# Two stacks of windowed attention on one core: inverse roots by logarithm, exponential and a Newton step, one-instruction rotation, keys and normalisation on other engines

## The chip, the core and the metric

The kernel runs on one core of one Trainium2 chip. A core has five engines, each with a queue of its own that it works off strictly in order: PE (TensorE, the matrix multiplier), DVE (VectorE), ACT (ScalarE), POOL (GpSimd) and SP (SyncE, which only issues DMAs here). They meet through semaphores: an instruction may wait until a count is reached, and everything behind it on the same engine waits with it. The metric is the device time of one execution in microseconds (us). Before the change three runs took 6517.31, 6517.33 and 6531.7 us; the median is 6517.33 us.

## What is computed

One sequence of 2048 tokens of width 128 goes through a recurrent block, a stack of six layers, a block of full attention, and the same stack of six layers again. Only the stack is touched by the change. One layer of it, cut from the reference:

```python
qkv = x @ Wqkv                      # 16 heads of 64: q, k, v of 1024 columns each
q = l2norm(q) * qs                  # t / max(norm(t), 1e-12), per token and head
k = l2norm(k) * ksc
q = q * cos * scale + rotate_half(q) * sin * scale
k = k * cos * inv + rotate_half(k) * sin * inv
out = local_attention(q, k, v)      # windows of 32 queries; keys: own window and the one before
x = x + out @ Wo
a, gate = split(layernorm(x) @ W1 + b1)
x = x + a * gelu(gate) @ W2 + b2    # inner width 341
```

`rotate_half` swaps the two halves of each head's 64 columns and negates one of them.

## The kernel before

`build_window_stack` emits one stack and is called twice. The 2048 tokens are 16 tiles of 128; four tiles are a group, and one pass over a group is a turn. A stack is 6 layers by 4 groups, so both stacks together are 48 turns, run as hardware loops over layer and group on every engine. Each engine's program for a turn is written out by hand (`tensor_turn`, `scalar_turn`, `vector_turn`, `gpsimd_turn`), and the order of the calls in these functions is the order of the engine's queue. The work is software-pipelined: while tile j is in its attention, tile n = j + 1 is projected, rotated and normalised.

For tile n, PE projects q, k and v into PSUM (L758, two halves each). ACT squares q and k (`square_of`, L948). DVE multiplies each by a table of cosines and sines into a product of twice the width (`products`, L1116), and sums the squares per head (`norms`, L1122, once for q and once for k). POOL's `rotate` adds the two parts of the product crosswise, in two instructions of half a head each (L1275, L1276), clamps the sum of squares (L1282) and raises it to the power -1/2 (L1284). DVE's `normalise` (L1128) then multiplies the rotated q or k by that factor. The norm can be taken before the rotation's result is there, because the factor is one number per token and head.

In the next iteration PE transposes q and k (`transpose_qk`, L770; each as two halves), and ACT copies them out (`store_q`, L962; `store_k`, L973). The keys of the last window of the previous tile are needed too, scaled by a decay; POOL writes them (`previous_keys`, L1291). PE computes the scores (L782 adds the mask, L786 multiplies), DVE takes the maximum and subtracts it (`softmax`, L1134 and L1137), ACT takes the exponential (L980), DVE sums and inverts (`sum_up`, L1142 and L1144). An iteration later PE transposes the probabilities (L800), ACT copies them (L986), PE multiplies with the values (`attend`, L812), DVE divides by the sums (`divide`, L1150), PE transposes the context (`transpose_context`, L825), ACT copies it (`store_context`, L993), PE projects it out (`project_out`, L833) and DVE adds it to the residual (`add_attention`, L1179).

The iterations j = 1, 2, 3 of a turn are called tile 1, 2 and 3 below; tile 1 lacks the q projection, which the turn before has done. What follows them is the tail: the attention of the last tile, the projections for the next turn, the layer norm (L1204, L1209 and L1214 on DVE, the inverse root on POOL at L1312 and L1314) and the feed-forward part (L894, L895, the Gelu on ACT at L1049, L1225 on DVE, L901).

PSUM is used by a fixed order: three wide slots of two banks hold projections, scores and contexts in turn, and two narrow banks hold transposes and the output projection in turn. A use waits until the use of the same slot before it has been read (`wait_room`). So the second half of the next tile's q transposes waits for `add_attention`, which frees the bank of `project_out`; the scores of tile j wait for `products` of k, which frees theirs. The weights of q, k and v have one buffer; at a layer's end SP loads the next layer's as soon as PE has issued the last v projection (12 times).

The middle of an iteration on PE, before the change:

```python
transpose_qk(pe, turn, j, 1)
attend(pe, turn, j - 1)
project(pe, projected, n, "v")
transpose_context(pe, turn, j - 1)
scores(pe, turn, j)
project_out(pe, turn, j - 1)
```

Of the kernel before, what the change touches and what calls it, by code (L numbers as in the profile page):

```python
# [12 lines left out]
ALU = mybir.AluOpType  # L13
# [6 lines left out]
P = 128  # L20
T = 2048
NT = T // P
H = 16
# [465 lines left out]
def build_window_stack(nc, nth, chain, settle, ps, xtok, ident, identb, minus_half, small, d, sem, add_phase,  # L489
# [4 lines left out]
    with ExitStack() as mem:  # L494
# [18 lines left out]
        sq = [sb(f"sq{i}", [P, H, DH]) for i in range(2)]  # L513
        stat = sb("stat", [P, 2, 2, H])
# [45 lines left out]

    prod_sb = signal("prod_sb", 2 * GT, 5)
    sums = signal("sums", 2 * GT, 5)
    normed = signal("normed", 2 * GT, 4)
# [10 lines left out]
    clamped, rinv = signal("clamped", 2 * GT, 5), signal("rinv", 2 * GT, 5)  # L574
    rotated = signal("rotated", 2 * GT, 5)
    k_prev = signal("k_prev", GT, 2)
# [264 lines left out]
    def tensor_turn(pe, turn, layer, g):  # L841
# [4 lines left out]
        for j in range(1, GT):  # L846
# [59 lines left out]
    def scalar(act):  # L906
        for s in (xs_sb, xf_sb, xs_moved, xf_moved, squared, v_sb, qkT_sb, exp_sb, pT_sb, cT_sb, xnT_sb, gelu_sb):
# [6 lines left out]
        begin, square_of, store_v, store_q, store_k, _, _, exponentials, _ = scalar_steps(act)  # L914
# [3 lines left out]
        store_v(base, 0)  # L918
        store_q(base, 0)
# [4 lines left out]
        exponentials(base, 0)  # L924
        store_q(base, 1)
# [5 lines left out]
    def scalar_steps(act):  # L931
# [13 lines left out]
        def square_of(turn, j, u):  # L945
            proj.wait(act, turn, 3 * j + u)
            sums.wait(act, turn, 2 * j + u - 2)
            act.activation(sq[u][:].rearrange("p a b -> p (a b)"), wide_slot(("qk"[u], j)), ACT.Square) \  # L948
                .then_inc(squared.sem, 1)

# [51 lines left out]
        def feed_forward_input(turn, group):  # L1002
# [6 lines left out]
                exponentials, feed_forward_input)  # L1009

    def scalar_turn(act, turn, layer, g):
        following = (g + 1) % NG
        (begin, square_of, store_v, store_q, store_k, store_probabilities, store_context,
         exponentials, feed_forward_input) = scalar_steps(act)
        for j in range(1, GT):
# [7 lines left out]
            store_v(projected, n)  # L1023
            store_context(turn, j - 1)
# [11 lines left out]
        feed_forward_input(turn, g)  # L1036
        square_of(turn + 1, 2, 0)
# [7 lines left out]
        for c, (o, m) in enumerate(FCH):  # L1045
# [4 lines left out]
                .then_inc(gelu_sb.sem, 1)  # L1050
        store_q(turn + 1, 1)
# [13 lines left out]
    def vector(v):  # L1065
        for s in (prod_sb, sums, normed, maxed, shifted, summed, inverted, ctx_sb, x1, bn_done, mv_done,
                  xn_sb, u_sb, x2):
            s.start(v, nth)
# [26 lines left out]
        k_prev.wait(v, end, 1)  # L1095
        rotated.wait(v, end, 4)
        rinv.wait(v, end, 4)
# [824 lines left out]
```

## Time and profile before

| what | us |
|---|---|
| median of the runs | 6517.33 |
| span of the profiled execution | 6521.8 |
| both stacks, 48 turns, ordinary turn | 85.06 each |
| PE busy in such a turn | 75.25 |
| DVE busy | 67.53 |
| POOL busy | 62.38 |
| ACT busy | 46.22 |

The profiled execution's span is 6521.8 us, 4.5 us (0.07%) above the median of the runs. Busy times are from one turn between two equal points of DVE's queue, 1050.78 and 1135.84 us. Some matmul ends are modelled and overlap a little, so busy PE time is an upper figure. In the timelines below, "x4" merges four instructions into one row, and the bracket at the end of a row is the time the engine stood idle before it, with what ended the idleness.

### The profile page before, as it was taken

How to read it: one execution, taken by the hardware profiler on the slowest of the kernel's cores; microseconds unless marked ns; L12 is line 12 of the kernel's file. 1: busy time of each engine (PE TensorE's matmuls, PEld its weight loads, DVE VectorE, ACT ScalarE, POOL GpSimd, SP SyncE). 2: the span in 40 equal slices, each digit the busy share in tenths (PEclk: the TensorE clock that was granted, in tenths of full speed). 3: DMA queues.
4: the chain of work that ended last, by engine and by line, in shares of the span. 5: the costliest groups of instructions: out<-in, count | busy, mean ns of one | idle time of the engine just before them, and what ended most of it. 6: DMA issues, size and time to landing. Idle time of an engine off the chain costs nothing. (4 is left out here: it accounts for less than half of the span.)

```text
span 6521.8 us, 142043 instructions
## 1 busy us (share of the span) xinstructions
PE 5578.1 (86%) x49788; PEld 3877.4 (59%) x49788; DVE 5012.8 (77%) x6239; ACT 3769.5 (58%) x6856; POOL 3423.8 (52%) x2170
## 2 busy tenths in 40 slices
PE   3688888888888868998998999986888888888888
PEld 1455555555555546777777777764555555555555
DVE  4677777777777776887887888886778877778777
ACT  2455545554455536777777777763555555555554
POOL 1667667766666752210210211125777777777777
PEclk7899999999999989999999999998999999999999
DMA  1122121212212120000000000001221222121212
GB/s 37 46 51 65 45 60 50 65 50 56 51 49 67 49 52 2 2 3 2 3 3 1 3 3 1 1 18 55 51 68 45 67 51 65 48 68 49 64 51 61
DMA packets 184952, 257.28 MB, mean 39 GB/s; under 512 B 54984, under 2 KB 79940, under 8 KB 182468
## 3 DMA queue, kind: packets, MB, share of 16 engines
q1 hardware_dynamic: 184516, 251.14, 14.9%
q8 instruction: 313, 5.13, 0.4%
q14 instruction: 123, 1.01, 0.1%
HBM read 44.44 MB, written 1.05 MB: 7 GB/s over the span
## 5 line engine op out<-in xcount | busy, mean ns | idle before, releaser
L1116 DVE TENSOR_TENSOR f_prod<-ps,f_tab 128x2048 f32<-128x2048 f32 x394 | 901.4, 2288 | 459.7 <-ACT f_sq L948 448.5
L758 PE MATMUL ps<-f_wqkv,f_xs 128*128 128x512 f32 x2360 | 1186.8, 627 | 61.5 <-issue 38.1
L1284 POOL TENSOR_TENSOR f_stat<-f_stat,minus_half 128x16 f32<-128x16 f32 x394 | 1154.2, 2929 | 32.8
L1275 POOL TENSOR_TENSOR f_qk<-f_prod 128x512 f32<-128x512 f32 x394 | 504.0, 1279 | 764.5 <-DVE f_prod L1116 592.2
L1128 DVE TENSOR_TENSOR f_qk<-f_qk,f_stat 128x1024 f32<-128x1024 f32 x392 | 706.9, 1813 | 190.0 <-POOL f_stat L1284 188.5
L1765 DVE TENSOR_REDUCE b_mx<-ps 128x1 f32<-128x512 f32 x1028 | 685.6, 688 | 200.0 <-PE ps L1494 193.8
L1641 ACT ACTIVATE b_p_hi<-ps 128x512 fp32r<-128x512 f32 x1024 | 614.3, 600 | 285.0 <-PE ps L1502 273.1
L1760 DVE TENSOR_TENSOR b_p_lo<-ps,b_p_hi 128x512 fp32r<-128x512 f32 x1024 | 684.7, 683 | 53.1 <-ACT b_p_hi L1641 50.5
L1844 POOL TENSOR_TENSOR b_both<-b_qkv 128x1024 f32<-128x1024 f32 x36 | 68.2, 1894 | 1243.5 <-ACT b_qkv L1626 1243.5
L1502 PE MATMUL ps<-ident,b_pr 128*128 128x128 f32 x4096 | 639.0, 279 | 86.2 <-DVE b_p_lo L1760 64.8
L948 ACT ACTIVATE f_sq<-ps 128x1024 f32<-128x1024 f32 x394 | 404.0, 1025 | 521.8 <-PE ps L758 521.8
L1658 ACT ACTIVATE b_pr<-ps,b_nm 128x512 f32<-128x512 f32 x1024 | 699.7, 689 | 0.1
L758 PEld LDWEIGHTS ps<-f_wqkv,f_xs 128*128 128x128 f32 x2360 | 419.1, 198 | 420.1 <-issue 415.3
L1502 PEld LDWEIGHTS ps<-ident,b_pr 128*128 128x128 f32 x4096 | 473.4, 141 | 304.0 <-DVE b_p_lo L1760 255.7
L1276 POOL TENSOR_TENSOR f_qk<-f_prod 128x512 f32<-128x512 f32 x394 | 645.5, 1638 | 0.0
L1514 PE MATMUL ps<-b_p_hi,b_v 128*128 128x256 f32 x2048 | 568.2, 309 | 1.4
L980 ACT ACTIVATE f_pr<-f_pr 128x1024 f32<-128x1024 f32 x194 | 205.1, 1057 | 599.6 <-DVE f_pr L1137 598.2
L770 PE MATMUL ps<-ident,f_qk 128*128 128x128 f32 x3120 | 442.7, 278 | 113.3 <-DVE f_hT L1179 55.2
L770 PEld LDWEIGHTS ps<-ident,f_qk 128*128 128x128 f32 x3120 | 359.2, 142 | 272.7 <-issue 145.2
L1514 PE MATMUL ps<-b_p_lo,b_v 128*128 128x256 f32 x2048 | 511.5, 282 | 0.0
L1493 PE MATMUL ps<-b_k_hi,b_q 128*128 128x512 f32 x1028 | 476.5, 463 | 28.7 <-ACT b_pr L1658 27.7
L973 ACT ACTIVATE f_kT<-ps 64x512 f32<-64x512 f32 x776 | 457.9, 590 | 32.1 <-PE ps L770 22.8
(195 smaller groups left out, 11252.0 us busy)
## 6 DMA issues: line engine op xcount, KB each, us to landing
f_vbd<-f_vtok SPq DMA_DIRECT2D x1176, 128.0 KB, 2.3
f_vbd<-f_vtok SPq DMA_DIRECT2D x784, 64.0 KB, 2.0
f_wqkv<-in_Wqkv SPq DMA_DIRECT2D x14, 1536.0 KB, 8.1
f_wo<-in_Wo SPq DMA_DIRECT2D x12, 512.0 KB, 4.0
f_tabs<-in_tabs SPq DMA_DIRECT2D x2, 2048.0 KB
f_w<-in_W SPq DMA_DIRECT2D x12, 341.0 KB, 3.0
f_w<-in_W SPq DMA_DIRECT2D x24, 64.0 KB
b_w<-in_b_Wkv SPq DMA_DIRECT2D x18, 64.0 KB, 2.0
```

The costliest lines, as they stand in the source:

```text
L758: last = pe.matmul(dst[:, 512 * half:512 * half + 512], xs[:, j * P:(j + 1) * P], w, start=True, stop=True)
L770: last = pe.transpose(narrow_bank(use)[:, c * P:(c + 1) * P], src, ident[:])
L1116: v.tensor_tensor(prod[u][:], src.unsqueeze(2).broadcast_to([P, H, 2, DH]), tab[j % 2][:, u].unsqueeze(1).broadcast_to([P, H, 2, DH]), ALU ...
L1128: v.tensor_tensor(buf[:], buf[:], stat[:, j % 2, u, :].unsqueeze(2).broadcast_to([P, H, DH]), ALU.mult).then_inc(normed.sem, 1)
L1276: pool.tensor_tensor(dst[:, :, half:], src[:, :, 0, half:], src[:, :, 1, 0:half], ALU.add) \
L1284: pool.tensor_tensor(st, st, minus_half[:, 0:H], ALU.pow).then_inc(rinv.sem, 1)
L1502: last = pe.transpose(ps[:, PT_BANK + b % 2, k * P:(k + 1) * P], pr[i % 2][:, (KB * b + k) * P:(KB * b + k + 1) * P], ident[:])
L1514: last = pe.matmul(ps[:, C_BANK, 0:QG * P], v2[:, t, h2].rearrange("p r c -> p (r c)"), part[:, t].rearrange("p a b -> p (a b)"), start=(t ...
L1641: act.activation(p_hi[g % 2][:, KB * b:KB * b + KB, i % QG, :], ps[:, PT_BANK + b % 2, :].rearrange("p (a c) -> p a c", c=P), ACT.Copy) \
L1658: act.activation(pr[i % 2][:, 512 * b:512 * b + 512], ps[:, b, :], ACT.Exp, bias=nm[:, i % 2:i % 2 + 1], accum_out=rs[:, i // QG % 4, i % ...
L1760: v.tensor_tensor(p_lo[g % 2][where], ps[:, PT_BANK + b % 2, :].rearrange("p (a c) -> p a c", c=P), p_hi[g % 2][where].bitcast(F32), ALU.s ...
L1765: v.tensor_reduce(mx[:, i % 2, b:b + 1], ps[:, b, :], axis=AX.X, op=ALU.max).then_inc(bank_max.sem, 1)
```

## The change

The change touches both stacks.

- The inverse square root leaves POOL. DVE sums the squares of q and k in one instruction over both, and clamps it there. ACT computes a first guess as exp(-0.5 ln(2^20 s)) on 128 x 32 numbers; DVE improves it by one Newton step of three small instructions (`refine`). The powers of two are taken out again in the constants.
- The rotation is one addition over a whole q or k, with the two halves of the second operand read in reverse order by a negative stride.
- The normalisation moves from DVE to POOL, behind the rotations of the same tile.
- The decayed keys move from POOL to ACT, as a scaled copy at the head of `store_k`.
- PE issues the scores before it transposes the context.
- ACT is told to load the table set that holds both logarithm and exponential before the loop and after the last Gelu of a turn.
- In the tail, POOL's second rotation stands ahead of the layer norm's inverse root, and DVE's `refine` for the next turn's tile 1 stands between the layer norm's statistics and its normalisation. In the first tiles of a stack, `refine` of tile 1 stands behind the softmax of tile 0.

```diff
@@ PE, an iteration
             project(pe, projected, n, "v")
+            scores(pe, turn, j)
             transpose_context(pe, turn, j - 1)
-            scores(pe, turn, j)
             project_out(pe, turn, j - 1)
@@ ACT
+        def inverse_roots(turn, j):
+            clamped.wait(act, turn, j)
+            act.activation(logs[:], stat[:, j % 2, :], ACT.Ln, scale=2.0 ** 20).then_inc(logged.sem, 1)
+            logged.wait(act, turn, j)
+            inverse_sb.wait(act, turn, j - 1)
+            act.activation(guess[:], logs[:], ACT.Exp, scale=-0.5).then_inc(guessed.sem, 1)
...
             s_ps.wait(act, turn, j - 2)
-            k_prev.wait(act, turn, j - 1)
+            qkT_sb.wait(act, turn, 4 * j - 1)
+            act.activation(kT[j % 2][:, :, :, 0:WIN], kT[1 - j % 2][:, :, :, P:P + WIN], ACT.Copy,
+                           scale=decay[:, 0:1]).then_inc(k_prev.sem, 1)
...
             store_k(turn, j)
             store_v(projected, n)
+            inverse_roots(projected, n)
             store_context(turn, j - 1)
...
         feed_forward_input(turn, g)
+        inverse_roots(turn + 1, 1)
         square_of(turn + 1, 2, 0)
...
+        act.preload_act_table_set("natural_log_exp_and_others")
         store_q(turn + 1, 1)
@@ DVE
+        def norms(turn, j):
+            v.tensor_reduce(stat[:, j % 2, :], sq[:].rearrange("p u a b -> p (u a) b"), axis=AX.X, op=ALU.add) \
+                .then_inc(sums.sem, 1)
+            sums.wait(v, turn, j)
+            v.tensor_scalar(stat[:, j % 2, :], stat[:, j % 2, :], 1e-24, None, ALU.max).then_inc(clamped.sem, 1)
+
+        def refine(turn, j):
+            guessed.wait(v, turn, j)
+            s_a, s_b = step[:, 0, :], step[:, 1, :]
+            v.tensor_tensor(s_a, guess[:], guess[:], ALU.mult).then_inc(step_a.sem, 1)
+            step_a.wait(v, turn, j)
+            v.scalar_tensor_tensor(s_b, s_a, -0.5 * 2.0 ** 30, stat[:, j % 2, :], ALU.mult, ALU.mult) \
+                .then_inc(step_b.sem, 1)
+            step_b.wait(v, turn, j)
+            normed.wait(v, turn, 2 * j - 3)
+            v.scalar_tensor_tensor(inverse[:, j % 2].rearrange("p u a -> p (u a)"), s_b, 1.5 * 2.0 ** 10, guess[:],
+                                   ALU.add, ALU.mult).then_inc(inverse_sb.sem, 1)
...
                 products(projected, n, 0)
-                norms(projected, n, 0)
             products(projected, n, 1)
+            norms(projected, n)
             divide(turn, j - 1)
-            norms(projected, n, 1)
-            normalise(projected, n, 0)
+            refine(projected, n)
             softmax(turn, j)
             add_attention(j - 1)
-            normalise(projected, n, 1)
             sum_up(turn, j)
         products(turn + 1, 1, 0)
-        norms(turn + 1, 1, 0)
         divide(turn, GT - 1)
         products(turn + 1, 1, 1)
         add_attention(GT - 1)
-        norms(turn + 1, 1, 1)
+        norms(turn + 1, 1)
...
         last.then_inc(mv_done.sem, 1)
+        refine(turn + 1, 1)
         rstd_sb.wait(v, turn, 0)
...
         softmax(turn + 1, 0)
         products(turn + 1, 2, 0)
-        normalise(turn + 1, 1, 0)
-        normalise(turn + 1, 1, 1)
         sum_up(turn + 1, 0)
@@ POOL
         prod_sb.wait(pool, turn, 2 * j + u)
         qkT_ps.wait(pool, turn, 4 * (j - 2) + 2 * u + 1)
-        pool.tensor_tensor(dst[:, :, 0:half], src[:, :, 0, 0:half], src[:, :, 1, half:], ALU.add)
-        pool.tensor_tensor(dst[:, :, half:], src[:, :, 0, half:], src[:, :, 1, 0:half], ALU.add) \
-            .then_inc(rotated.sem, 1)
-        st = stat[:, j % 2, u, :]
-        sums.wait(pool, turn, 2 * j + u)
-
-        settle(pool)
-        pool.tensor_scalar(st, st, 1e-24, None, ALU.max).then_inc(clamped.sem, 1)
-        clamped.wait(pool, turn, 2 * j + u)
-        pool.tensor_tensor(st, st, minus_half[:, 0:H], ALU.pow).then_inc(rinv.sem, 1)
...
+        pool.tensor_tensor(dst[:].rearrange("p h (a c) -> p h a c", **halves),
+                           src[:, :, 0, :].rearrange("p h (a c) -> p h a c", **halves),
+                           src[:, :, 1, :].rearrange("p h (a c) -> p h a c", **halves)[:, :, ::-1, :],
+                           ALU.add).then_inc(rotated.sem, 1)
+
+    def normalise(pool, turn, j, u):
+        buf = qk[j % 2][u]
+        rotated.wait(pool, turn, 2 * j + u)
+        inverse_sb.wait(pool, turn, j)
+        pool.tensor_tensor(buf[:], buf[:], inverse[:, j % 2, u, :].unsqueeze(2).broadcast_to([P, H, DH]),
+                           ALU.mult).then_inc(normed.sem, 1)
...
             if j > 1:
-                previous_keys(pool, turn, j)
                 rotate(pool, projected, (j + 1) % GT, 0)
             rotate(pool, projected, (j + 1) % GT, 1)
+            for u in range(2):
+                normalise(pool, projected, (j + 1) % GT, u)
         tables(pool, turn + 1, following_layer, following, 1)
-        previous_keys(pool, turn + 1, 0)
         rotate(pool, turn + 1, 1, 0)
         tables(pool, turn + 1, following_layer, following, 2)
+        rotate(pool, turn + 1, 1, 1)
...
-        rotate(pool, turn + 1, 1, 1)
-        previous_keys(pool, turn + 1, 1)
+        for u in range(2):
+            normalise(pool, turn + 1, 1, u)
         rotate(pool, turn + 1, 2, 0)
```

## Rows read from the trace of the kernel before

**Rows 1.** Windows view: length, busy PE, PEld, DVE, ACT, POOL (instructions), clock, DMA.
```profile
1050.78:1135.84 85.06, 75.25 (x788) 48.73 (x787) 67.53 (x64) 46.22 (x69) 62.38 (x43) 0.96 0.19 49
4340.00:6522.00 2182.00, 1876.91 (x19308) 1219.56 (x19306) 1710.05 (x1652) 1155.75 (x1722) 1561.08 (x1039) 0.95 0.22 57
```
**Rows 2.** Chain that ended last, a piece of one tile 2: start, us, what.
```profile
4924.81 2.28 DVE f_prod L1116
4927.09 1.14 DVE f_cn L1150
4928.35 1.09 PE ps L825 x8
```
**Rows 3.** Timeline of PE in one turn: start, us, line, instructions, idle before.
```profile
1062.70 0.60 PE L770 MATMUL ps<-ident,f_qk 128*128 128x128 f32 x4
1063.68 0.66 PE L770 MATMUL ps<-ident,f_qk 128*128 128x128 f32 x4 [0.38 <-DVE f_hT L1179]
...
1074.10 1.09 PE L825 MATMUL ps<-ident,f_cn 128*128 128x128 f32 x8 [0.78 <-DVE f_cn L1150]
...
1079.57 0.60 PE L770 MATMUL ps<-ident,f_qk 128*128 128x128 f32 x4
...
1092.47 1.16 PE L825 MATMUL ps<-ident,f_cn 128*128 128x128 f32 x8 [2.12 <-DVE f_cn L1150]
...
1099.44 0.60 PE L770 MATMUL ps<-ident,f_qk 128*128 128x128 f32 x4
...
1121.45 0.66 PE L885 MATMUL ps<-ident,f_xn 128*128 128x128 f32 x4 [2.76 <-DVE f_xn L1214]
...
1132.12 2.81 PE L901 MATMUL ps<-f_uT,f_w 128*128 128x512 f32 x6 [0.53 <-DVE f_uT L1225]
```
**Rows 4.** Timeline of DVE in the same turn.
```profile
1082.23 1.67 DVE L1128 TENSOR_TENSOR f_qk<-f_qk,f_stat 128x1024 f32<-128x1024 f32 x1 [1.73 <-POOL f_stat L1284]
...
1120.03 1.37 DVE L1214 TENSOR_SCALAR f_xn<-ps,f_mv,f_rstd 128x128 f32<-128x128 f32 x4 [1.59 <-POOL f_rstd L1314]
```
**Rows 5.** Timeline of ACT in the same turn, tile 2.
```profile
1068.76 1.03 ACT L948 ACTIVATE f_sq<-ps 128x1024 f32<-128x1024 f32 x1 [0.59 <-PE ps L758]
1069.68 2.41 ACT L973 ACTIVATE f_kT<-ps 64x512 f32<-64x512 f32 x4
...
1074.85 1.09 ACT L993 ACTIVATE f_cT<-ps 128x512 f32<-128x512 f32 x2 [0.39 <-PE ps L825]
```
**Rows 6.** Groups by line and shape: count, busy us, mean ns, idle before.
```profile
L1284 POOL TENSOR_TENSOR f_stat<-f_stat,minus_half 128x16 f32<-128x16 f32 x394 | 1154.2, 2929 | 32.8
L1275 POOL TENSOR_TENSOR f_qk<-f_prod 128x512 f32<-128x512 f32 x394 | 504.0, 1279 | 764.5 <-DVE f_prod L1116 592.2 <-PE ps L770 172.3
L1854 POOL TENSOR_TENSOR b_both<-b_qkv,b_rinv 128x2048 f32<-128x2048 f32 x34 | 123.4, 3651 | 1.5 <-POOL b_rinv L1846 1.4
L1122 DVE TENSOR_REDUCE f_stat<-f_sq 128x16 f32<-128x1024 f32 x394 | 476.3, 1209 | 0.0
L190 DVE TENSOR_REDUCE small<-f_prod 128x16 f32<-128x2048 f32 x2 | 4.6, 2286 | 0.1
L1144 DVE RECIPROCAL f_rs<-f_rs 128x16 f32<-128x16 f32 x194 | 49.1, 253 | 6.7
L413 ACT ACTIVATE a_tiny<-a_tiny 128x1 f32<-128x1 f32 x1 | 0.2, 217 | 0.0
L1049 ACT ACT_TABLE_LOAD x48 | 61.6, 1283 | 131.4 <-PE ps L895 131.4
```
**Rows 7.** One line's instructions: count, ns min/median/max, first and last start, forms.
```profile
L1128 DVE TENSOR_TENSOR f_qk<-f_qk,f_stat x392: 1221/1674/2287, 189.7 to 6502.6; 128x1024 f32<-128x1024 f32 x196
```
**Rows 8.** Timeline of PE at a layer's end, tile 3.
```profile
5106.20 1.95 PE L758 MATMUL ps<-f_wqkv,f_xs 128*128 128x512 f32 x4 [0.85 <-DMA f_wqkv<-in_Wqkv]
```
**Rows 9.** Timeline of PE in the second stack's first tiles.
```profile
4469.03 1.91 PE L770 MATMUL ps<-ident,f_qk 128*128 128x128 f32 x8 [2.62 <-DVE f_pr L1137]
```
**Rows 10.** Timeline of DVE there.
```profile
4471.35 0.25 DVE L1144 RECIPROCAL f_rs<-f_rs 128x16 f32<-128x16 f32 x1
```

More of the change, by code:

```diff
@@ L512, in build_window_stack @@
         prod = [sb(f"prod{i}", [P, H, 2, DH]) for i in range(2)]
-        sq = [sb(f"sq{i}", [P, H, DH]) for i in range(2)]
-        stat = sb("stat", [P, 2, 2, H])
+        sq = sb("sq", [P, 2, H, DH])
+        stat = sb("stat", [P, 2, 2 * H])
+        logs = sb("logs", [P, 2 * H])
+        guess = sb("guess", [P, 2 * H])
+        step = sb("step", [P, 2, 2 * H])
+        inverse = sb("inverse", [P, 2, 2, H])
         qk = [[sb(f"qk{i}{u}", [P, H, DH]) for u in range(2)] for i in range(2)]
@@ L946, in square_of @@
             proj.wait(act, turn, 3 * j + u)
-            sums.wait(act, turn, 2 * j + u - 2)
-            act.activation(sq[u][:].rearrange("p a b -> p (a b)"), wide_slot(("qk"[u], j)), ACT.Square) \
+            sums.wait(act, turn, j - 1)
+            act.activation(sq[:, u].rearrange("p a b -> p (a b)"), wide_slot(("qk"[u], j)), ACT.Square) \
                 .then_inc(squared.sem, 1)
+        def inverse_roots(turn, j):
[4 more added lines that the diff above has]
+            act.activation(guess[:], logs[:], ACT.Exp, scale=-0.5).then_inc(guessed.sem, 1)
         def store_v(turn, j):
@@ L1065, in vector @@
     def vector(v):
-        for s in (prod_sb, sums, normed, maxed, shifted, summed, inverted, ctx_sb, x1, bn_done, mv_done,
-                  xn_sb, u_sb, x2):
+        for s in (prod_sb, sums, clamped, step_a, step_b, inverse_sb, maxed, shifted, summed, inverted, ctx_sb, x1,
+                  bn_done, mv_done, xn_sb, u_sb, x2):
             s.start(v, nth)
@@ L1094, in vector @@
         exp_sb.wait(v, end, 0)
-        k_prev.wait(v, end, 1)
+        k_prev.wait(v, end, 0)
         rotated.wait(v, end, 4)
-        rinv.wait(v, end, 4)
+        normed.wait(v, end, 3)
         qkT_sb.wait(v, end, 5)
@@ L1153, in divide @@
                 .then_inc(ctx_sb.sem, 1)
-        return products, norms, normalise, softmax, sum_up, divide
+        return products, norms, refine, softmax, sum_up, divide
     def vector_first_tiles(v):
-        products, norms, normalise, softmax, sum_up, _ = vector_steps(v)
+        products, norms, refine, softmax, sum_up, _ = vector_steps(v)
         for j in range(2):
@@ L1161, in vector_first_tiles @@
                 products(base, j, u)
-                norms(base, j, u)
-            for u in range(2):
-                normalise(base, j, u)
+            norms(base, j)
+            if j == 0:
+                refine(base, j)
         softmax(base, 0)
         sum_up(base, 0)
+        refine(base, 1)
         products(base, 2, 0)
-        norms(base, 2, 0)
     def vector_turn(v, turn, layer, g):
         vec = lambda c, m=P: vecs[0:m, bass.ds(layer, 1), c]
-        products, norms, normalise, softmax, sum_up, divide = vector_steps(v)
+        products, norms, refine, softmax, sum_up, divide = vector_steps(v)
         def add_attention(j):
@@ L1235, in gpsimd @@
     def gpsimd(pool):
-        for s in (tab_sb, clamped, rinv, rotated, k_prev, rstd_a, rstd_sb):
+        for s in (tab_sb, rotated, normed, rstd_a, rstd_sb):
             s.start(pool, nth)
@@ L1268, in rotate @@
     def rotate(pool, turn, j, u):
-        half = DH // 2
+        halves = dict(a=2, c=DH // 2)
         dst, src = qk[j % 2][u], prod[u]
@@ L1314, in gpsimd_turn @@
         pool.tensor_tensor(rstd[:], rstd[:], minus_half[:, 0:GT], ALU.pow).then_inc(rstd_sb.sem, 1)
-        rotate(pool, turn + 1, 1, 1)
-        previous_keys(pool, turn + 1, 1)
+        for u in range(2):
+            normalise(pool, turn + 1, 1, u)
         rotate(pool, turn + 1, 2, 0)
```

42 lines of the change are left out of this document (16 added, 26 removed).

## The prediction, made before the change was run

> **What bounds the kernel now.** Read the windows first: an ordinary turn is 85.06 us, of which PE is busy 75.25, DVE 67.53, POOL 62.38 and ACT 46.22; the second stack as a whole shows the same shares [rows 1]. PE is nearest to the bound, but some 10 us of a turn are PE waiting, and only those can be won, since the change leaves PE's instructions alone. The chain that ended last says who holds PE up: it runs from the product of k on DVE straight through the division to PE's transposes of the context [rows 2], because DVE works these off in a row and PE issues scores and output projection behind those transposes.
>
> PE's own timeline then gives the places [rows 3]. Tile 2 lasts from 1062.70 to 1079.57, 16.87 us; tile 3 to 1099.44, 19.87 us. The same instructions are in both. Tile 2 holds two waits: 0.38 for the residual add that frees a narrow bank, 0.78 for the division. Without them it is 15.71 us, PE's floor for a tile. In tile 3 the wait for the division is 2.12, and the remaining excess is slower PE work after it. DVE is late there because it sat 1.73 us waiting for POOL's power at 1082.23 before a normalisation [rows 4]: the power takes 2.93 us, twice a tile [rows 6]. In the tail PE waits 2.76 for the layer norm and 0.53 for the last factor of the feed-forward part [rows 3].
>
> **The change part by part.** The sum is made against the profiled span of 6521.8 us; the median of the runs is 4.5 us lower, so 4.5 is taken off at the end.
>
> *DVE gets shorter.* Two normalisations leave, 1.67 us each in the median [rows 7]. Two sums of 1.21 become one of twice the width, 2.29 [rows 6], so nothing. A clamp and three small steps come: each is taken as 0.25 us, the reciprocal on 128x16 [rows 6], 1.0 together (bounds 0.6 to 1.6, since the numbers are twice as many and each waits for the one before). DVE is 2.3 us a tile better off, and above all it no longer waits for the power. What is late next must be walked.
>
> *POOL gets shorter.* Two powers leave, 5.86 us a tile. A rotation in one instruction costs between 1.83 (half of the 128x2048 multiplication, 3.65) and 2.56 (two of today's halves of 1.28) [rows 6]; I take 2.4, nearer to the halves, whose operands have the same short runs. A normalisation on POOL costs 1.83, again half of 3.65, which is the same form, a factor broadcast over 64 columns; the upper bound is 2.56.
>
> Against this move: the same multiplication took DVE 1.22 us where nothing disturbed it [rows 7], so POOL needs half as much again. The Trainium skill, GPSIMD Engine Reference, section 4.1 (Engine selection), advises against two-input elementwise work on GpSimd as about twice as slow as on VectorE. By that rule the normalisation would be an estimated 2.44 us; the row's 1.83 is milder, and either is inside my bounds.
>
> *The new round trip*, in a tile 2 counted from its first q transpose. The square of k starts at 1068.76 and takes 1.03 [rows 5], ending 7.09 after 1062.70; the residual wait shrinks by 0.23 (below), so 6.86. Product 2.28 [rows 2]: 9.14. Sum 2.29: 11.43, clamp 0.25: 11.7. On ACT logarithm and exponential, 0.22 each (the 128x1 activation [rows 6]) and 0.2 between: 12.35. Meanwhile DVE divides, 1.14 [rows 2]: 12.85. Refinement 0.75: 13.6. POOL's normalisation of q with its semaphores 1.95: 15.55. PE wants it at the start of the next tile, 16.31 (next paragraph). So 0.76 us is spare; k's normalisation follows by 17.4 and is wanted five microseconds later. The chain DVE to ACT to DVE to POOL to PE is nearly as long as a tile, and it is the part I trust least.
>
> *PE's order.* Scores no longer wait for the division, which now lies beside them; the waits of 0.78 and 2.12 go. In exchange the output projection follows the context's transposes directly, and must wait for ACT's copy. The copies started 0.75 after the transposes did (1074.10 to 1074.85) and two take 1.09 [rows 3, 5], so the first half is ready about 1.4 after the start, while the transposes take about 0.95: 0.45 us of new wait in each of three tiles (bounds 0 and 0.8). The residual add finds DVE free, but must wait for the projection: 0.15 instead of 0.38. Tiles 2 and 3 thus take 15.71 + 0.45 + 0.15 = 16.31, which saves 0.56 and 3.56. Tile 1 has no wait for the division today and pays 0.45.
>
> *ACT gets longer* by a key copy (0.55, half of the 1.09 for two copies of that size [rows 5]) and 0.65 for the two functions, 5 us a turn on an engine busy 46 of 85. The copy stands ahead of the four k copies, which end at 1072.1 [rows 5], 9.4 after the tile's start; with it and the smaller residual wait 9.7, some 0.7 before PE is ready for the scores (it stood idle from 1073.32, so 10.4). What it hides behind is PE's values product and v projection; without that cover it costs 0.55 a tile. The logarithm waits for DVE's clamp with the context copies queued behind it; the transposes that these copy can't start before the division's end at 12.85, and ACT is through with the pair at 12.35.
>
> *Tail.* The wait of 0.53 disappears, as DVE no longer normalises twice ahead of the feed-forward products. The residual wait at its start gives 0.23. The refinement for the next turn stands between statistics and layer norm, where DVE idles 1.59 us for POOL [rows 4]; three small steps of 0.75 fit in, but need the SBUF while POOL works there. DVE's two-input instruction shows the interference: 1.22 at best, 2.29 at worst [rows 7]. I charge 0.3 (bounds 0 and 0.75). The Trainium skill, SBUF — State Buffer, section "SBUF: two separate sides", says that DVE instructions with two SBUF inputs and GpSimd instructions lock each other out for a whole instruction; by that rule the refinement could end only with POOL's inverse root, which is my upper bound. Tail: +0.46.
>
> *Sum.* An ordinary turn gains 0.56 + 3.56 + 0.46 - 0.45 = 4.13 us. Twelve of 48 turns hold a layer's end, where the q projection waits for the new weights, 0.85 us today [rows 8]. That load starts at the last v projection, whose place moves little, so what is won before it is lost in a longer wait; about 1.5 remains (tile 3 and tail, less slower PE work after the wait; bounds 0.5 and 2.5). 36 x 4.13 + 12 x 1.5 = 149 + 18 = 167. In each stack's first tiles the refinement of tile 1 stands behind the sum of tile 0, which ends at 4471.6 [rows 10]; with 0.75 and 1.95 PE's transposes come at 4474.3 and not at 4469.03 [rows 9], 5 us twice: -10. Net 157: 6521.8 - 157 - 4.5 = **6360 us**.
>
> **Rivals.** *(a) The round trip becomes the loop.* With POOL's multiplication at 2.56, steps of 0.4 and semaphores at the upper end, normalised q arrives 15.55 + 0.73 + 0.6 + 0.3 = 17.2 in, 0.9 late, in the three places where a tile or the tail starts with it. 3 x 0.9 x 48 = 130: about 6490. For it: four hand-overs between engines in series, only 0.76 spare. Against: each has a nearby row, and bounds seldom add up.
>
> *(b) Slower: the tables are reloaded.* A load takes 1.28 us [rows 6]. If the logarithm and the exponential each bring one, the guess comes 2.57 later, and ACT's context copies queue behind it. Then in a tile the guess is there at 14.9, refinement at 15.65, softmax follows at 18.05 and the residual add at 18.3; tiles 2 and 3 take about 17.9 each, tile 1 1.6 more than today, and the tail 0.1 less (the layer norm stands behind the refinement). Per turn 1.6 + 1.0 - 2.0 - 0.1 = +0.5: 6517 + 25 = about 6542. It decides once the hand-over is over 2.2 us longer than I have walked it. Against: today's loop has 48 loads for the Gelu [rows 6] and none at the exponentials beside copies and squares, so functions of one set live together, and the change asks for a set with both. The Trainium skill, ScalarE: Activation LUTs, section "Table sets: the hidden batching unit", says that this set holds both; if so there is one load for the pair at most.
>
> *(c) No change.* DVE's lateness is replaced by an equal one, say scores late by ACT's key copies and by the v copies behind them. It takes 1.4 us a tile; the walk finds 0.7 spare. 6517.
>
> *(d) Better.* Copies ahead of PE's need, no interference in the tail: 36 x 1.65 + 12 x 0.5 = 65 more, about 6295.
>
> **How the numbers follow.** My forecast, 6300 to 6430 (the bounds of the copy wait, the refinement and the layer ends), gets 0.70; (a) 0.12; (b) 0.05; (c) 0.05; (d) below 6300 gets 0.08. The range that should hold 8 in 10 adds the near end of (a) and of (d): 6290 to 6440. A measurement of this kernel tells about 0.3%, 20 us, from no change. Faster by more: 0.70 + 0.12 + 0.08 less a little of (a)'s upper end, 0.88; same 0.06; slower 0.06.
>
> **What would show it.** Tile 3 as long as tile 2, near 16.3 us; no PE wait for the division; new PE waits of about 0.45 before the output projection, released by ACT's context copies; POOL's normalisation ending before PE's q transposes ask for it, with DVE never waiting for POOL but in the layer norm; two or three table loads a turn; the wait at a layer's end grown from 0.85 to two or more. Waits of the q transposes for POOL would mean (a), table loads at the logarithm (b), scores waiting for ACT's k copies (c). The prediction is wrong if the small steps on DVE and ACT cost far more than 0.25 us each, or if POOL's reversed read is slow enough to reach into the refinement.

## The result, and the profile after

The changed kernel takes 6338.84 us in the median (6332.88 to 6348.61, four runs), the kernel before 6524.51 us beside it (6517.31 to 6540.49, four runs): a ratio of 0.9711, 95% interval 0.9692 to 0.9729. That is 186 us less where 157 were forecast, and inside the range of 6290 to 6440. The profiled execution has a span of 6333.5 us, 188.3 less than the 6521.8 before.

Windows view of the kernel after, one ordinary turn of 80.06 us (the mean of the second stack's is 80.95) and the second stack from its first turn's end to its last's (columns as in [rows 1]):

```profile
4859.09:4939.15 80.06, 73.35 (x788) 48.26 (x787) 56.78 (x68) 50.84 (x81) 38.01 (x22) 0.98 0.20 52
4450.63:6320.95 1870.32, 1707.20 (x18080) 1116.19 (x18079) 1307.21 (x1564) 1171.20 (x1841) 874.02 (x506) 0.97 0.23 59
```

Against [rows 1] DVE and POOL have fallen by a sixth and by two fifths in a turn, and ACT has risen. PE, with the same 788 instructions, fills 92% of the turn instead of 88%. The timeline of PE, tile 2 of another turn and a tail, answers to [rows 3]:

```profile
4685.37 1.11 PE L891 MATMUL ps<-ident,f_xn 128*128 128x128 f32 x4 [2.74 <-DVE f_xn L1242]
...
4712.28 1.40 PE L776 MATMUL ps<-ident,f_qk 128*128 128x128 f32 x8
...
4725.21 1.09 PE L831 MATMUL ps<-ident,f_cn 128*128 128x128 f32 x8
4726.70 2.02 PE L839 MATMUL ps<-f_cT,f_wo 128*128 128x128 f32 x16 [0.40 <-ACT f_cT L1012]
4728.56 1.31 PE L776 MATMUL ps<-ident,f_qk 128*128 128x128 f32 x8
```

Tile 2 runs from 4712.28 to 4728.56, 16.28 us (16.87 before). The context's transposes wait for nothing; the output projection waits 0.40 for ACT's copy. The layer norm still costs PE 2.74 in the tail. The new round trip in the same tile, from the timeline of all engines (start, us, engine, line):

```profile
4718.03 1.02 ACT L958 ACTIVATE f_sq<-ps 128x1024 f32<-128x1024 f32 x1 [0.59 <-PE ps L764]
4719.09 2.29 DVE L1138 TENSOR_TENSOR f_prod<-ps,f_tab 128x2048 f32<-128x2048 f32 x1 [0.30 <-ACT f_sq L958]
4721.30 2.28 DVE L1143 TENSOR_REDUCE f_stat<-f_sq 128x32 f32<-128x2048 f32 x1
4723.61 0.34 DVE L1146 TENSOR_SCALAR f_stat<-f_stat 128x32 f32<-128x32 f32 x1
4723.87 1.21 DVE L1180 TENSOR_TENSOR f_cn<-ps,f_rs 128x1024 f32<-128x1024 f32 x1
4723.98 0.23 ACT L963 ACTIVATE f_logs<-f_stat 128x32 f32<-128x32 f32 x1 [0.17 <-DVE f_stat L1146]
4724.24 0.23 ACT L966 ACTIVATE f_guess<-f_logs 128x32 f32<-128x32 f32 x1
4725.00 0.17 DVE L1152 TENSOR_TENSOR f_step<-f_guess 128x32 f32<-128x32 f32 x1
4725.43 0.19 DVE L1158 SCALAR_TENSOR_TENSOR f_inverse<-f_step,f_guess 128x32 f32<-128x32 f32 x1
4725.71 3.76 POOL L1311 TENSOR_TENSOR f_qk<-f_qk,f_inverse 128x1024 f32<-128x1024 f32 x2 [1.80 <-DVE f_inverse L1158]
```

ACT computes the guess while DVE divides, and DVE finds it ready. The first of POOL's two normalisations ends near 4727.6; PE wants it at 4728.56. The groups by line answer to [rows 6]:

```profile
L1302 POOL TENSOR_TENSOR f_qk<-f_prod 128x1024 f32<-128x1024 f32 x394 | 934.2, 2371 | 1811.8 <-DVE f_prod L1138 1567.6 <-PE ps L776 239.4
L1311 POOL TENSOR_TENSOR f_qk<-f_qk,f_inverse 128x1024 f32<-128x1024 f32 x392 | 737.3, 1902 | 295.9 <-DVE f_inverse L1158 295.9
L1146 DVE TENSOR_SCALAR f_stat<-f_stat 128x32 f32<-128x32 f32 x196 | 62.0, 316 | 6.8
L986 ACT ACTIVATE f_kT<-f_kT,f_decay 128x512 f32<-128x512 f32 x194 | 139.5, 719 | 0.0
L1070 ACT ACT_TABLE_LOAD x48 | 61.6, 1283 | 134.9 <-PE ps L901 134.9
L1072 ACT ACT_TABLE_LOAD x48 | 61.6, 1283 | 0.9
```

**Where the time went.** From one turn's second feed-forward product to the next, the means of the 17 ordinary turns of a stack are, by the starts of PE's rows:

| us | before | after | gained |
|---|---|---|---|
| first stack, turn | 90.50 | 85.19 | 5.31 |
| second stack, turn | 84.63 | 80.95 | 3.68 |
| of it: start and tile 1 | 15.65 | 16.09 | -0.44 |
| tile 2 | 16.87 | 16.28 | 0.59 |
| tile 3 | 18.97 | 16.34 | 2.63 |
| tail | 33.14 | 32.24 | 0.90 |

The first stack has longer turns in both kernels, and gains more. Nothing in the prediction says why: it had read one turn of 85.06 us in the first stack and taken it for the rule. On PE's timeline most turns of the first stack begin with idle time that the trace puts down to "issue", which means that PE waited for nothing shown. One such row of before, and one of after with the row behind it:

```profile
1315.12 1.90 PE L800 MATMUL ps<-ident,f_pr 128*128 128x128 f32 x8 [4.34 <-issue]
```
```profile
1097.21 1.26 PE L806 MATMUL ps<-ident,f_pr 128*128 128x128 f32 x8 [2.44 <-issue]
1098.26 3.44 PE L764 MATMUL ps<-f_wqkv,f_xs 128*128 128x512 f32 x4
```

Behind the gap four projections take 3.44 us that otherwise take 1.88; from 1098.26 to 1101.60 the granted clock is 0.53, close to the lower of its two levels (1.2 of 2.4 GHz). So the first question was how much of the 186 us belongs to the change.

### The profile page after: what moved, and what is told of

Same layout as the page of the kernel before. It is cut to its first block and busy times, and to the rows that moved or that the text cites. A ratio compares the mean times of both kernels' runs of the same rounds, so it can differ in the third digit from the quotient of the medians.

```text
span 6333.5 us, 141164 instructions
## 1 busy us (share of the span) xinstructions
PE 5538.6 (87%) x49788; PEld 3861.6 (61%) x49788; DVE 4487.2 (71%) x6433; ACT 3992.6 (63%) x7439; POOL 2224.4 (35%) x1184
## 5 line engine op out<-in xcount | busy, mean ns | idle before, releaser
L1302 POOL TENSOR_TENSOR f_qk<-f_prod 128x1024 f32<-128x1024 f32 x394 | 934.2, 2371 | 1811.8 <-DVE f_prod L1138 1567.6
L1311 POOL TENSOR_TENSOR f_qk<-f_qk,f_inverse 128x1024 f32<-128x1024 f32 x392 | 737.3, 1902 | 295.9 <-DVE f_inverse L1158 295.9
L1143 DVE TENSOR_REDUCE f_stat<-f_sq 128x32 f32<-128x2048 f32 x196 | 446.3, 2277 | 0.0
L839 PE MATMUL ps<-f_cT,f_wo 128*128 128x128 f32 x3072 | 384.8, 279 | 58.0 <-ACT f_cT L1012 58.0
L839 PEld LDWEIGHTS ps<-f_cT,f_wo 128*128 128x128 f32 x3072 | 361.4, 192 | 110.9 <-ACT f_cT L1012 88.0
```

The source lines that it names most:

```text
L839: last = pe.matmul(narrow_bank(("o", j))[:, 0:P], wo[:, hp, :], cT[:, hp, :], start=(hp == 0), stop=(hp == HP - 1))
L1302: pool.tensor_tensor(dst[:].rearrange("p h (a c) -> p h a c", **halves), src[:, :, 0, :].rearrange("p h (a c) -> p h a c", **halves), src[ ...
L1311: pool.tensor_tensor(buf[:], buf[:], inverse[:, j % 2, u, :].unsqueeze(2).broadcast_to([P, H, DH]), ALU.mult).then_inc(normed.sem, 1)
```

## Experiments

**1. Where PE's loop body lies in the program.** In the first stack, from 325 to 2150 us, DMA queue q8 (instructions) moved 164 packets of some 16 KB before the change and 176 after; in the second stack it moved almost none. Empty instructions ahead of a loop shift its body (the second number is 43 and 99 in two of the kernels):

```diff
             s.start(pe, nth)
+        for _ in range((110, 155)[nth]):
+            settle(pe)
         pe.wait_ge(n0, nth + 1)
```

Both bodies on a good place, changed kernel:

> The changed kernel with 110 empty instructions in PE's queue ahead of the first stack's loop and 155 ahead of the second's, so that the loop bodies (1649 instructions of 64 bytes) start 9 and 0 instructions after a multiple of 256. Theory F: in the changed kernel's first stack the loop body straddles one block of 256 instructions (16 KB) too many, and blocks are fetched anew in each turn; the trace has 190 instruction packets of 16 KB from 325 to 2300 us and 4 in the second stack, and most turns of the first stack begin with 2.4 to 3.0 us in which PE waits for nothing shown. With both bodies on a good place neither stack has that gap: about 30 instruction packets or fewer over the first stack, its ordinary turn down from 85.2 to about 81, the second stack unchanged at 81. 23 turns x 4.2 = 97 us less: about 6240. Rival G: the first stack's turns are longer for another reason (its clock, its place in the program, the first loop of the program); then no change, 6339 within 20.

Measured: 6241.08 us (6238.7 to 6244.69), ratio to before 0.956 (0.9544 to 0.9576). No instruction packet is left in the first stack; its ordinary turn is 80.92 us.

The same for the kernel before:

> The kernel before the change, with 110 and 155 empty instructions on PE ahead of the two loops (bodies start 9 and 1 after a multiple of 256). Theory F: the gap of 3 to 4.6 us that begins most turns of its first stack goes, and with it the slower PE work behind it: its ordinary turn from 90.5 to about 85, 23 x 5.7 = 131 us less, about 6390. Then the change itself, compared without such gaps, is worth 6390 - 6240 = about 150 us, near the 157 that the prediction's sum gave; the other 30 us of the measured 186 come from a gap that became shorter. Rival G: 6521 within 20.

Measured: 6390.25 us (6387.7 to 6391.56), ratio 0.9791 (0.9774 to 0.9807); ordinary turns 84.86 and 84.62 in the two stacks.

The gap moved into the second stack, at two places:

> As the kernel with both bodies on a good place, but 43 empty instructions in place of 155 ahead of the second stack's loop, so that its body starts 144 after a multiple of 256. Theory F: the first stack has no gap, and the second now has it, with some 190 instruction packets there and turns of about 85 instead of 81: the sum stays where the changed kernel is, about 6340. If a body that starts 144 after a multiple is still on a good place, neither has it: about 6240. Rival G (the first stack is slower for being the first): turns stay 85.2 and 81, time 6339 too, but with the gaps where they were; the trace tells the two apart.

Measured: 6262.4 us (6256.98 to 6268.3), ratio 0.9594 (0.9578 to 0.961). Neither 6340 nor 6240: only five turns of the second stack had the gap.

> The changed kernel with 110 empty PE instructions ahead of the first stack's loop and 99 ahead of the second's: the bodies start 9 and 200 after a multiple of 256. With a start of 144 in the second stack only 5 of its turns had the gap, each with about 9 instruction packets (45 in all), and the kernel took 6262 us. Theory F: a body that starts well inside the bad region, like the changed kernel's first stack at 155, has the gap in nearly all turns, in whichever stack it stands: some 180 instruction packets from 4350 us on, second-stack turns of about 85 us, none of it in the first: 6241 + 23 x 4.2 = about 6338. Rival: the second stack can have the gap only now and then, for a reason of its own (the first is slower for being the first): 6240 to 6270 again.

Measured: 6342.94 us (6338.89 to 6347.17), ratio 0.9721 (0.9699 to 0.9742). Instruction queue (packets, MB, share) and PE's waits for "issue" (us, times, longest) in the second stack, first with a start of 144, then of 200:

```profile
q8 instruction: 45, 0.74, 0.2%
PE ps L808 <- issue: 15.0, 5, 3.9
```
```profile
q8 instruction: 207, 3.39, 0.7%
PE ps L808 <- issue: 63.0, 23, 3.5
```

Nine packets for each gap, in either: 45 for 5 and 207 for 23. With a start of 200 all 23 turn starts of the second stack have it, and the first stack none. So the gap belongs to the place of the code, not to the stack. The Trainium skill, Runtime: NRT & Kernel Launch, section "Instruction fetch mechanics", says that instructions are fetched in blocks of 256 and that a taken branch to a block outside the two held stalls until it is fetched. The 16 KB packets agree, and so does the gap's place, at the turn's start and nowhere inside a turn. A window of two blocks doesn't: on a good place a body of over six blocks ran all its turns without a packet.

What makes a place good or bad stays open. By the counts of the expectations the second body of the unpadded changed kernel starts 265 ahead of a multiple of 256, so 247 after one, and has no gap between its turns; yet counted in blocks it touches eight, as the bodies at 155 and 200 do.

Like for like, then, the change is worth 6390.25 - 6241.08 = 149 us. The other 186 - 149 = 37 us come from the gap, which with the slower work behind it costs 90.50 - 84.86 = 5.6 us a turn before and 85.19 - 80.92 = 4.3 after. Why it became shorter wasn't tried and stays open. The padded changed kernel beats both kernels; all that follows is padded in the same way, except the last.

**2. Order and relief apart.** The change puts PE's scores ahead and takes work off DVE. Undo the first in the changed kernel, and do it alone in the kernel before:

```diff
-            scores(pe, turn, j)
             transpose_context(pe, turn, j - 1)
+            scores(pe, turn, j)
```

> The padded changed kernel (both loop bodies on a good place, 6241 us) with one part undone: PE transposes the context ahead of the scores again, as before the change. Theory: the order carries the change, because DVE now divides only after the joined sum and the clamp. In a tile of the padded kernel the scores end at 4708.42 us and the division ends there too; without the 2.9 us of the scores ahead PE waits some 2.5 to 2.8 us for the division in each of three tiles, gets back the 0.40 of the copy wait, and pays some 0.4 for the residual add, which comes later behind the softmax: 2.6 x 3 x 48 = 374 us more, about 6600 (6450 to 6650). Rival: DVE's shorter queue alone would have done it; then only the copy wait of 0.40 is seen, which goes: 58 us less, 6183.

Measured: 6758.79 us (6756.16 to 6760.28), ratio 1.0376 (1.0336 to 1.0417).

> The padded kernel before the change (6390 us) with one part done alone: PE issues the scores ahead of the context's transposes. Theory: the waits for the division (0.78 in tile 2, 2.12 in the long kind of tile 3) go, a copy wait of 0.4 comes in three tiles: 0.4 gained in tile 2, 1.5 in tile 3, 0.4 lost in tile 1: 1.5 x 48 = 72 us less, about 6320, half of what the whole change gives. Rival: DVE, held by POOL's power, sets the tile whatever PE's order is; then 6390 within 20, and the wait for the division turns up at the residual add or at the q transposes.

Measured: 6382.39 us (6379.09 to 6382.91), ratio 0.9798 (0.9759 to 0.9836): 8 us less than 6390.

| us | context first | scores first |
|---|---|---|
| work divided as before | 6390 | 6382 |
| work divided as after | 6759 | 6241 |

The order by itself brings nothing: its 8 us vanish in the ratios, 0.9798 against the 0.9791 of the padded kernel before. The new division of work under the old order loses 369 us; both together gain 149. Alone, the order only moves PE's waits, as the rival had it (PE's timeline of that kernel):

```profile
4721.59 0.38 PE L784 MATMUL ps<-f_masks,identb 128*128 128x512 bf16 x1 [1.08 <-DVE f_prod L1118]
...
4728.89 0.66 PE L772 MATMUL ps<-ident,f_qk 128*128 128x128 f32 x4 [0.69 <-DVE f_hT L1181]
...
4738.57 1.09 PE L827 MATMUL ps<-ident,f_cn 128*128 128x128 f32 x8 [0.68 <-DVE f_cn L1152]
```

The product, the residual add and the division are all late now, since DVE is. With the relief but the old order, DVE divides behind the joined sum, and PE stands in front of the division (PE's timeline, then windows of the same stretch; the seventh column is the granted clock):

```profile
4750.48 1.40 PE L833 MATMUL ps<-ident,f_cn 128*128 128x128 f32 x8 [2.52 <-DVE f_cn L1182]
...
4752.24 1.93 PE L794 MATMUL ps<-f_kT,f_qT 128*32 128x128 f32 x32
...
4754.61 1.08 PE L794 MATMUL ps<-f_kT,f_qT 128*32 128x128 f32 x32
```
```profile
4750.48:4754.61 4.13, 4.13 (x42) 2.60 (x43) 0.39 (x2) 2.74 (x5) 3.63 (x2) 0.59 0.61 157
4754.61:4760.86 6.25, 5.87 (x61) 4.30 (x61) 4.11 (x5) 2.03 (x3) 0.82 (x2) 1.00 0.24 64
```

The wait is the forecast one, but the loss isn't: a tile takes 20.2 us, 3.9 more. The waits explain 2.52 + 0.38 - 0.40 = 2.5; the remaining 1.4 is PE work behind the wait at a granted clock of 0.59, mostly the lower level of 1.2 GHz, where 32 score products take 1.93 instead of 1.08. My expectation left that out, which is why 374 became 518. The division's place behind the joined sum is part of the change; the relief with the division ahead of that sum wasn't run, so the loss holds for this order on DVE only.

**3. The power, and how much the round trip has to spare.**

```diff
@@ ACT, an iteration (refine on DVE goes likewise)
-            inverse_roots(projected, n)
@@ POOL, behind both rotations
+            power(pool, projected, (j + 1) % GT)
```

> The padded changed kernel (6241 us) with POOL's power, on 128x32 in one instruction and behind both rotations, in place of logarithm, exponential and Newton step. Theory: the power takes 5.3 to 5.9 us (twice 2.93 at most). It can start at the clamp's end, 11.7 after a tile's start, ends at 17.0 to 17.6, the normalisation of q follows at 19.0 to 19.5, and PE wants it at 16.34: 2.9 us late in three places a turn: 2.9 x 3 x 48 = 418 us more, about 6660. Rival: the round trip over ACT gains nothing by itself, since POOL is busy only 35% and the normalisation has spare time: 6241 within 30.

Measured: 6820.58 us (6817.75 to 6825.98), ratio 1.0475 (1.0434 to 1.0516). The power's group, and PE's waits from 4700 to 5900 us:

```profile
L1306 POOL TENSOR_TENSOR f_inverse<-f_stat,minus_half 128x32 f32<-128x32 f32 x51 | 277.2, 5436 | 5.5 <-DVE f_stat L1145 2.6
```
```profile
PE ps L778 <- POOL f_qk L1313: 109.1, 38, 2.9
```

The wait is 2.9 us in each of three places a turn, as expected; the time is 580 and not 418 more, again with a lower granted clock, 0.92 over that stretch (0.96 in the padded kernel).

```diff
-            refine(projected, n)
             softmax(turn, j)
+            refine(projected, n)
```

> The padded changed kernel (6241 us) with DVE's three Newton instructions behind the softmax instead of ahead of it, so that the inverse roots come about 2.45 us later (the softmax's two instructions, 1.22 and 1.22) and nothing else is added. It measures what the round trip has to spare. Theory: normalised q now ends about 15.5 after a tile's start and is wanted at 16.34, so 0.85 is spare and 1.6 is lost in each of three places: 1.6 x 3 x 48 = 230 us more, about 6470. Rival (a) of the prediction in its strong form, no spare at all: 2.45 x 3 x 48 = 353 more, 6594. Rival: the round trip is far from the loop: 6241 within 20, or a little less as the residual add comes 0.6 earlier.

Measured: 6434.75 us (6431.5 to 6438.53), ratio 0.9874 (0.9857 to 0.989). PE's timeline and waits:

```profile
4747.43 1.09 PE L778 MATMUL ps<-ident,f_qk 128*128 128x128 f32 x8 [1.64 <-POOL f_qk L1313]
```
```profile
PE ps L778 <- POOL f_qk L1313: 68.9, 42, 1.7
```

2.45 later gives a wait of 1.64, so about 0.8 us was spare, near the 0.95 between POOL's 4727.6 and PE's 4728.56 in the timeline of after. Behind this shorter wait the transposes run at 1.09 us as elsewhere, and the granted clock from 4700 to 5900 us is 0.96, the padded kernel's. The loss is 194 and not 230: all turns now take 85.32, and those at a layer's end, which took 82 to 84 for the weights, pay less.

**4. Who normalises, who copies the keys, how the rotation is written.** Each part put back:

```diff
@@ DVE, an iteration (POOL's two calls go; tail and first tiles likewise)
             refine(projected, n)
+            normalise(projected, n, 0)
             softmax(turn, j)
             add_attention(j - 1)
+            normalise(projected, n, 1)
```

> The padded changed kernel (6241 us) with the two normalisations of a tile back on DVE (q ahead of the softmax, k ahead of the sum). Theory: DVE idles 0.83 + 0.78 + 1.48 = 3.1 us in a tile of the changed trace; two normalisations at 1.7 are 3.4, so DVE is some 0.3 to 0.6 over per tile: 0.45 x 3 x 48 = 65 us more, about 6305 (6241 to 6400). Rival: the move to POOL is worth nothing, since logarithm, exponential and Newton step had already freed DVE of POOL's power: 6241 within 20.

Measured: 6341.35 us (6336.5 to 6343.46), ratio 0.9734 (0.9696 to 0.9772): the move to POOL is worth about 100 us. DVE's and POOL's timelines in a tail, and two of PE's waits from 4700 to 5900 us:

```profile
4736.40 1.22 DVE L1167 TENSOR_TENSOR f_qk<-f_qk,f_inverse 128x1024 f32<-128x1024 f32 x1
4736.65 3.18 POOL L1315 TENSOR_TENSOR f_qk<-f_prod 128x1024 f32<-128x1024 f32 x1 [6.15 <-DVE f_prod L1140]
4737.54 3.37 DVE L1167 TENSOR_TENSOR f_qk<-f_qk,f_inverse 128x1024 f32<-128x1024 f32 x1
```
```profile
PE ps L778 <- DVE f_hT L1222: 21.7, 43, 0.5
PE ps L909 <- DVE f_uT L1268: 7.1, 10, 1.3
```

In the tiles a normalisation takes 1.22 us, less than the 1.7 that I counted. In every tail the second takes about 3.37: it starts inside a rotation on POOL and ends 1.1 us behind it, and that rotation, begun inside the first, takes 3.18 and not 2.37. The feed-forward's last factor is late again, and PE waits 0.5 for the residual add in every tile.

```diff
@@ POOL, an iteration (ACT's scaled copy goes)
+                previous_keys(pool, turn, j)
                 rotate(pool, projected, (j + 1) % GT, 0)
```

> The padded changed kernel (6241 us) with the decayed keys back on POOL, ahead of the rotations of a tile. Theory: ACT's 0.72 us a tile for this copy hid behind PE's values product and v projection, as the prediction had it (0.7 spare there), and POOL, busy 35%, has room for it: 6241 within 15. Rival (c) of the prediction: ACT's copies are late for the scores; then taking 0.72 away from ACT gains up to 0.7 x 4 x 48 = 134 us: about 6110.

Measured: 6234.19 us (6229.28 to 6237.94), ratio 0.9562 (0.9546 to 0.9578): 7 us less than with ACT's copies, 0.1%, which the intervals can't tell from nothing. That copy is hidden, and rival (c) falls.

```diff
-        pool.tensor_tensor(dst[:]..., src[:, :, 0, :]..., src[:, :, 1, :]...[:, :, ::-1, :], ALU.add)
+        pool.tensor_tensor(dst[:, :, 0:half], src[:, :, 0, 0:half], src[:, :, 1, half:], ALU.add)
+        pool.tensor_tensor(dst[:, :, half:], src[:, :, 0, half:], src[:, :, 1, 0:half], ALU.add)
```

> The padded changed kernel (6241 us) with each rotation as two instructions of half a head each, as before the change. Theory: POOL waits for the inverse roots after its rotations, so 2.56 instead of 2.37 us per rotation costs nothing: 6241 within 15. Rival: POOL's rotations end late enough to push the normalisations; twice 0.19 late in three places: up to 55 us more, 6296.

Measured: 6266.08 us (6264.08 to 6268.29), ratio 0.9615 (0.9599 to 0.9631): 25 us more, where I expected none. The normalisations are not late. DVE's clamp, beside the rotation, is (ns min/median/max; the padded kernel first):

```profile
L1148 DVE TENSOR_SCALAR f_stat<-f_stat x91: 180/342/449, 4363.6 to 6194.0; 128x32 f32<-128x32 f32 x91
```
```profile
L1148 DVE TENSOR_SCALAR f_stat<-f_stat x91: 180/474/504, 4350.6 to 6194.3; 128x32 f32<-128x32 f32 x91
```

The median grows by 0.13 us, and tiles 2 and 3 grow by as much (16.28 to 16.41; the rest is in tile 1 and the tail); the division behind the clamp has nothing to spare, as the scores end when it does. POOL's instruction holds the clamp:

```profile
4719.38 1.28 POOL L1306 TENSOR_TENSOR f_qk<-f_prod 128x512 f32<-128x512 f32 x1
4720.23 0.47 DVE L1148 TENSOR_SCALAR f_stat<-f_stat 128x32 f32<-128x32 f32 x1
```

The clamp ends 0.04 us after the rotation (4720.70 and 4720.66). In both kernels that holds, within 0.01, for all 148 clamps that meet a rotation; the 48 that meet none take 0.18.

**5. The table set.** Unpadded, against 6338.84 us:

```diff
-        act.preload_act_table_set("natural_log_exp_and_others")
```

> The changed kernel without its two instructions that name ACT's table set ahead of the loop and after the last Gelu. Theory: the set is then loaded at the first function that needs one, once per turn, as the loads in the changed trace (48 + 48) show one for the Gelu and one to come back; same count of loads, time 6339 within 20. Rival (b) of the prediction: without the named set logarithm and exponential each load their own, some 8 loads a turn instead of 2, each 1.28 us ahead of the context copies: 6 more per turn, the round trip 2.6 us longer, against 0.85 spare, in three places: 3 x 1.7 x 48 = 245 us more, about 6580.

Measured: 6486.04 us (6476.56 to 6487.74), ratio 0.9934 (0.9917 to 0.995). Groups of table loads, and ACT's timeline in one tile:

```profile
L962 ACT ACT_TABLE_LOAD x196 | 251.5, 1283 | 3.5
L965 ACT ACT_TABLE_LOAD x196 | 251.5, 1283 | 3.6
```
```profile
4737.18 1.28 ACT L962 ACT_TABLE_LOAD   x1
4738.48 0.23 ACT L962 ACTIVATE f_logs<-f_stat 128x32 f32<-128x32 f32 x1
4738.73 1.28 ACT L965 ACT_TABLE_LOAD   x1
4740.02 0.23 ACT L965 ACTIVATE f_guess<-f_logs 128x32 f32<-128x32 f32 x1
4740.16 1.07 ACT L1011 ACTIVATE f_cT<-ps 128x512 f32<-128x512 f32 x2
```

And PE's, at the start and near the end of another tile 2:

```profile
4808.88 1.27 PE L776 MATMUL ps<-ident,f_qk 128*128 128x128 f32 x8 [0.15 <-POOL f_qk L1309]
...
4823.99 2.02 PE L839 MATMUL ps<-f_cT,f_wo 128*128 128x128 f32 x16 [1.23 <-ACT f_cT L1011]
```

My theory for this run was wrong: without the named set each function brings its own, eight more loads a turn, and 147 us of the gain are lost. Rival (b) is a real mechanism that two lines keep away. It costs less than my 245 because 0.70 of the two loads' 2.57 us is covered: ACT waits 0.17 for the clamp anyway, and the guess, there at 4724.47 in the timeline of after, waits for DVE's division until 4725.00. With 0.85 spare, 1.02 is left in three places: 3 x 1.02 x 48 = 147. PE spends most of it ahead of the output projection, where it waits 1.23 instead of 0.40 for the context copies queued behind the loads; the rest is there at the q transposes, for POOL. The Trainium skill, ScalarE: Activation LUTs, section "Table sets: the hidden batching unit", says that one set holds both functions; the changed kernel agrees, with 2 loads a turn, one of them the Gelu's as in [rows 6]. This run shows that the set must be named here.

## Why the prediction was right, and where it was off

**The mechanism** stands: PE was held by a DVE that POOL's power held, and tile 3 is now as long as tile 2 (16.34 and 16.28; forecast 16.31 each). One reading has to be mended: the waits of 0.78 and 2.12 were credited to PE's order, and the order alone gives nothing that can be told from noise. In these runs order and relief each need the other. A second one: "above all it no longer waits for the power", the prediction says of DVE. With the power gone but the normalisations on DVE the kernel takes 6341 us, 49 of the 149 gained; taking them off DVE gives the other 100.

**Tile 1 and the copy wait.** 0.40 per tile, forecast 0.45; tile 1 with its start lost 0.44, forecast 0.45.

**Tile 3 was mis-sized**: 2.63 and not 3.56. The 19.87 of [rows 3] is the longer of two kinds, of which the second stack's mean is 18.97; where tile 3 was short the tail was longer. The tail gained 0.90, forecast 0.46, which gives some of it back. Its refinement cost PE nothing: the three steps take 0.16 to 0.19 us and are over when POOL's power for the layer norm starts, and the layer norm's wait is 2.74 after 2.76. So these steps didn't test the lock between DVE and GpSimd that the Trainium skill describes (SBUF — State Buffer, "SBUF: two separate sides"). The second normalisation in the tail that took 3.37 us beside a rotation, above, agrees with it. An ordinary turn gained 3.68, forecast 4.13.

**Durations.** Rotation 2.37 (2.4), normalisation 1.90 (1.83, and not the 2.44 that the factor of two of the Trainium skill, GPSIMD Engine Reference, section 4.1, gave), small steps 0.17 to 0.19 and clamp 0.32 (0.25 each), logarithm and exponential 0.23 (0.22) with no 0.2 between them, key copy 0.72 (0.55). The spare time of the round trip was forecast at 0.76 and measured at about 0.8.

**Layer ends** gained 84.31 - 81.90 = 2.4 us at five of the second stack's six, and lost 0.4 at the last (84.26 to 84.65): 1.9 in the mean, forecast 1.5. **The first tiles** cost 7 us in the first stack, but all that lies outside of the two stacks' turns took only 1 us more (5 in the padded kernels); forecast 10 lost.

**What was missed** is the gap at the turn's start in the first stack. It stood in the trace of before, and 37 of the 186 us come from it. Without it the sum of 157 stands against 149. The forecast gain fell short by 186 - 157 = 29 us, 37 from this term less the 8 by which the sum was too high; the forecast time is off by only 21, since the kernel before took 7 us more beside the changed one than the 6517 that the forecast started from. That 157 lies so close to 149 is partly luck, as tile 3 was taken too high and the tail too low.

**Rivals.** (a) doesn't occur, but lies only about 0.8 us away; with 2.45 more it comes, at 6435. (b) would have come without the named set, at 6486 instead of 6542, and still faster than before. (c) falls with the keys. (d) isn't what happened: the copies still cost 0.40 a tile.

## What to carry to other kernels

Read every turn's length, not one turn's: a gap before an engine's first instruction of a loop that waits for "issue", with packets on the instruction queue, can be a cost of where the code lies, which an edit elsewhere may move, and must be taken out before two kernels are compared. A reorder on the bound engine and a relief of the engine that feeds it can be worthless or harmful one by one; test the pair and each half. When a round trip between engines takes the place of one long instruction, compute its spare time, and look at the granted clock behind each wait beyond it: here waits of 2.5 us and more a tile brought slower work, and waits of 1.64 didn't.

## What the runs showed of the hardware

- A loop body of some 1650 PE instructions, started 0, 1, 9 or 247 instructions past a multiple of 256 (by the counts of the expectations), moved no instruction packets in its turns and had no gap above 0.2 us; started at 155 or 200 it had a gap of 2.4 to 4.7 us in most or all turns, with about nine packets of 16 KB each time; at 144 in 5 turns of the second stack.
- PE waits of 2.5 us in a tile were followed by 4.13 us at a granted clock of 0.59; waits of 1.64 us in a tile were not followed by slower products.
- POOL's power took 2.93 us on 128x16 and 5.44 on 128x32: 0.16 us a column and some 0.4 beside.
- A clamp of 128x32 on DVE took 0.18 us by itself. Beside POOL's rotation it took 0.34 or 0.47 in the median, and ended 0.04 us behind the rotation each time.
- One addition over 128x1024 with the halves read in reverse took POOL 2.37 us, two over 128x512 took 2.55; with the two, the clamp beside them ended later by 0.13 us.
